# Read of the memory in layer 2: the rows' normalisation on ScalarE, and VectorE's reciprocal and maximum under one join

## The edit

ScalarE takes over the normalisation of the rows: `norm` of tile k+3 stands in its list behind the exponentials of tile k+1 and ahead of `take_p`. VectorE no longer has it. In VectorE's lap the reciprocal of the sums (`share`, with its wait for the readout) now stands ahead of the maximum, one join serves both, and the negation of the maximum and the product with `valid` follow together under a second join.

```diff
--- before.py
+++ after.py
@@ -2510,6 +2510,12 @@
                 act.sem_inc(e_ready, 2)
                 act.sem_inc(pt_ready, 1)
 
+                def norm(r, k):
+                    t = 4 * r + k
+                    at(act, tl.turned, t + 1)
+                    nc.scalar.activation(tl.xn[k % 2][:], flat(env.x[:, bass.ds(t, 1), :]), ACT.Identity, bias=env.nmr[:, bass.ds(t, 1)],
+                                         scale=env.rstd[:, bass.ds(t, 1)]).then_inc(tl.xn_ready, 1)
+
                 def exps(r, k):
                     t, u = 4 * r + k, k % 2
                     at(act, nm_ready, t + 1)
@@ -2532,9 +2538,14 @@
                         tl.take(act, r, k + 2)
                     if not last or t + 1 < NT:
                         exps(r, k + 1)
+                    if not last or t + 3 < NT:
+                        norm(r, k + 3)
                     take_p(r, k)
 
+                norm(0, 0)
+                norm(0, 1)
                 tl.take(act, 0, 0)
+                norm(0, 2)
                 tl.take(act, 0, 1)
                 exps(0, 0)
                 four_by_four(act, body)
@@ -2576,28 +2587,25 @@
                     t = 4 * r + k
                     last = isinstance(t, int)
                     scores_left, sums_left = not last or t + 1 < NT, not last or t > 0
-                    if not last or t + 3 < NT:
-                        tl.norm(vec, c, r, k + 3)
+                    if sums_left:
+                        share(r, k - 1)
                     if scores_left:
                         maximum(r, k + 1)
-                        c.join()
+                    c.join()
+                    if scores_left:
                         maximum_end(r, k + 1)
                     if sums_left:
-                        share(r, k - 1)
+                        share_end(r, k - 1)
                     c.join()
                     if scores_left:
                         vec.sem_inc(nm_ready, 1)
                     if sums_left:
-                        share_end(r, k - 1)
-                        c.join()
                         residual(r, k - 1)
                         c.join()
                         residual_end(r, k - 1)
                     if k == 0 or k == 4:
                         c.close()
 
-                for k in range(3):
-                    tl.norm(vec, c, 0, k)
                 maximum(0, 0)
                 c.join()
                 maximum_end(0, 0)
```

## The program it belongs to

```python
xn = _layernorm(x)                                   # (64, 256)
s = xn @ ctx.T / sqrt(256) + mask_bias               # (64, 64)
p = softmax(s, axis=-1)
x = x + (p @ ctx) * any_valid                        # residual
```

## Where the time went without the edit

| | before |
|---|---|
| device time, median of 3 | 3454.31 us (3453.85 to 3458.41) |
| the profiled execution | 3461.12 us, span 3459.3 us |
| the loop of the memory's read, first to last maximum | 1785.8 to 1885.4 us |
| VectorE busy, 1811.6 to 1824.5 us (four laps) | 7.83 us of 12.90 |
| ScalarE busy, the same stretch | 4.54 us of 12.90 |
| TensorE busy, the same stretch | 9.76 us of 12.90, granted clock 0.74 |

### One profiled run, no edit

How to read it: one execution, slowest core, us unless ns; L and a number is a source line. 1 busy time by engine, 2 the same in 40 slices (tenths; PEclk the granted TensorE clock), 3 DMA queues, 4 the chain that set the end, 5 groups by cost and what they waited for, 6 DMA issues and landing times. The chain is left out here.

```text
span 3459.3 us, 65793 instructions
## 1 busy us (share of the span) xinstructions
PE 2808.0 (81%) x21026; PEld 1983.8 (57%) x21027; DVE 1892.7 (55%) x3886; ACT 1432.1 (41%) x3183; POOL 865.2 (25%) x867
## 2 busy tenths in 40 slices
PE   1999999997889373699956559948638999999998
PEld 0344444443767252567644548738527888888886
DVE  7899999992652587521355521164663434444333
ACT  0677777776222352323223315513332333333332
POOL 3022222100001455120310060155322333322332
PEclk9999999998999797599977579979868999999999
DMA  6133333322401100311230024431132222222222
GB/s 193 37 106 108 100 102 107 106 56 76 135 0 51 30 28 7 125 53 61 69 131 0 8 96 137 122 92 51 41 116 92 73 75 66 71 74 71 74 74 64
DMA packets 255163, 266.55 MB, mean 77 GB/s; under 512 B 51011, under 2 KB 207328, under 8 KB 254966
## 3 DMA queue, kind: packets, MB, share of 16 engines
q1 hardware_dynamic: 245750, 238.84, 23.0%
q0 software_dynamic: 9216, 25.12, 2.1%
HBM read 184.69 MB, written 83.76 MB: 78 GB/s over the span
## 5 line engine op out<-in xcount | busy, mean ns | idle before, releaser
L683 DVE TENSOR_REDUCE l0a_mx<-l0a_ps_a 128x4 f32<-128x1024 f32 x512 | 597.2, 1217 | 57.8 <-PE l0a_ps_a L559 51.3
L648 ACT ACTIVATE l0a_pr<-l0a_ps_e 128x512 f32<-128x512 f32 x1024 | 534.3, 600 | 116.3 <-PE l0a_ps_e L570 116.1
L3597 POOL TENSOR_TENSOR x_res<-x_res,l3f_wb 128x512 f32<-128x512 f32 x192 | 249.1, 1297 | 655.5 <-ACT x_res L3560 574.0
L3646 DVE TENSOR_TENSOR x_res<-x_res,l3f_ps_u 128x512 f32<-128x512 f32 x192 | 132.2, 688 | 370.2 <-POOL x_res L3597 370.2
L570 PE MATMUL l0a_ps_e<-l0a_q,l0a_k 128*128 128x256 bf16 x2048 | 325.1, 277 | 4.9 <-ACT l0a_pr L648 4.9
L3566 ACT ACTIVATE l3f_hh<-x_res 128x512 fp32r<-128x512 f32 x192 | 121.4, 632 | 443.5 <-DVE x_res L3646 443.5
L3463 PE MATMUL l3f_ps_g<-l3f_xt,l3e_gate 128*128 128x512 f32 x1152 | 303.3, 399 | 0.0
L3463 PE MATMUL l3f_ps_u<-l3f_xt,l3e_up 128*128 128x512 f32 x1152 | 294.4, 391 | 0.0
L586 PE MATMUL l0a_ps_m<-l0a_pr,l0a_v 128*20 128x256 f32 x4096 | 272.4, 384 | 0.1
L570 PEld LDWEIGHTS l0a_ps_e<-l0a_q,l0a_k 128*128 128x128 bf16 x2048 | 146.4, 98 | 196.6 <-ACT l0a_pr L648 129.4
L3491 PE MATMUL l3f_ps_y<-l3f_hh,l3e_down 128*128 128x512 f32 x768 | 239.2, 393 | 18.3 <-DVE l3f_hl L3652 18.3
(11 more groups left out here) (542 smaller groups left out, 5105.7 us busy)
## 6 DMA issues: line engine op xcount, KB each, us to landing
l3f_wb<-l_token_weights SPq DMA_DIRECT2D x128, 192.0 KB, 2.8
l3f_wb<-l_token_weights SPq DMA_DIRECT2D x128, 128.0 KB, 3.0
l0a_q<-l0a_qs SPq DMA_DIRECT2D x128, 96.0 KB
l0a_k<-l0a_ks SPq DMA_DIRECT2D x128, 96.0 KB
slots_in<-zero SPq DMA_DIRECT2D x1, 10240.0 KB, 33.1
l2e_xi<-slots_in SPq DMA_DIRECT2D x80, 128.0 KB, 2.1
slots_out<-l2e_yo SPq DMA_DIRECT2D x80, 128.0 KB, 1.7
l3f_wb<-l_token_weights SPq DMA_DIRECT2D x128, 64.0 KB, 2.6
```

Source lines behind the costliest of these rows:

```text
L648: nc.scalar.activation(pr[(i % 2) * G + g][:], ps_e[n % EB][:], ACT.Exp).then_inc(e_done, 1)
L683: nc.vector.tensor_reduce(mx[t % 2][:, :, 2 * gp:2 * gp + 2, i].rearrange("p c g -> p g c"), ps_a[gp][:], AX.X, ALU.max).then_inc(a_free, 1)
L3597: nc.gpsimd.tensor_tensor(h(n), h(n), wb[n % 2][:], ALU.mult).then_inc(m_done, 1)
L3646: nc.vector.tensor_tensor(h(n), h(n), ps_u[n % 2][:], ALU.mult).then_inc(h_done, 1)
```

## Timing with the edit

The kernel now needs 1.3% more time.

The changed kernel took 3501.98 us (median of 4 runs, 3494.68 to 3505.96) against 3456.36 us (3453.85 to 3460.19) of the kernel before on the same chip: a ratio of 1.0129, 95% interval 1.0107 to 1.015, so 45.6 us more.

What follows compares the result with a forecast made beforehand. It took the loop as bound by TensorE, VectorE and ScalarE taking turns: 4.36 us a lap, some 5.5 us with TensorE slow, taken as 4.7 us, 1.5 us more for about 28 laps. +42 us gives 3496 us, range 3478 to 3518.

Steps and rivals of the forecast that it cites:

- The three engines take turns instead of overlapping: In the 32-tile pipeline: TensorE's whole lap, VectorE's reciprocal and maximum, ScalarE's exponentials and norm follow one another, 4.36 us.
- Both halves of the change matter, the norm's place most: In each lap: norm queued behind exponentials on ScalarE, VectorE's maximum only after the readout wait; no separate sizes.
- The sum of 4.36 us for a lap with TensorE quick: One lap: TensorE 2.27, maximum, reciprocal and joins about 0.86, exponentials 0.37, hand-over 0.27, norm 0.59 us.
- the hand-over from norm to turn: Between the norm's end and TensorE's turn in a lap: 0.27 us, read from the kernel before.
- TensorE's part: In a lap, from the turn to the end of the readout: 2.27 us with TensorE quick.
- The slow lap: A lap whose readout matmul pair takes 1.06 instead of 0.69 us: some 5.5 us.
- The mean lap and the count: In the pipeline of 32 tiles: 4.7 us a lap, 1.5 us more than before, for about 28 laps, +42 us.
- The statistics hide in VectorE's idle time: On VectorE, every fourth lap: the statistics of four tiles fit into its new idle time; no size given.
- The forecast for a norm that is ready in time: VectorE's lap about 2.6 us, 0.6 us less for 31 laps, kernel about 3435 us; chance of faster 0.05.

## Afterwards

### Why the prediction was right

The main cause of the 45.6 us is the place of the norm in ScalarE's list. It stands behind the exponentials of tile k+1, which are released behind the readout, the last work of TensorE's lap; TensorE's next lap begins with the turn of the rows that this norm makes. Readout, VectorE's reciprocal and maximum, exponentials, norm, turn and the next readout so form a ring in which each waits for the one ahead. Moving that one statement to the head of ScalarE's lap, with the same instructions on the same engines, took the kernel from 3501.98 to 3446.7 us. With the norm left in its place, but the exponentials released ahead of VectorE's wait for the readout, which cuts the ring at another joint, it took 3469.9 us.

Point by point:

- *The three engines take turns instead of overlapping.* Right. In a lap at a granted clock of 0.92 the steps add up to the lap with nothing beside them: VectorE 0.78 us, exponentials 0.36, norm 0.59, turn to the end of the readout 2.17, hand-overs 0.09, together 3.99 us from one reciprocal to the next. TensorE's matmuls waited 55.2 us for the norm, in 29 laps. The Trainium skill, PSUM — Partial Sum Buffer, section "Engine vs sequencer instructions", states that the queues of ScalarE, VectorE and GpSimd are strict FIFO. The trace agrees: the norm of a tile started at 1815.95 us, 0.36 us after the exponentials ahead of it, though its input rows were there and its buffer was free a whole lap of TensorE earlier.
- *Both halves of the change matter, the norm's place most.* The prediction named the norm's place and VectorE's wait ahead of the maximum in one breath. With the norm's move alone the kernel took 3486.26 us (30 us more than before), with VectorE's new order alone 3455.87 us (no difference), with both 45.6 us more. So the new order costs nothing by itself and lengthens the ring once it exists, by the maximum that then stands inside it.
- *The size of a lap.* The sum of 4.36 us for a lap with TensorE quick was too large: 3.99 us were measured in the lap just added up, 3.78 to 4.31 in the seven quick laps. The term that was most mis-sized is the hand-over from norm to turn, forecast as 0.27 us from VectorE's old norm; it was 0.05 us in this lap and in 15 laps of 28, and 0.20 to 0.26 in the other 13. TensorE's part was 2.17 instead of 2.27. The slow lap was forecast as 5.5 us and measured as 5.26 to 5.46.
- *The mean lap and the count.* 4.7 us for about 28 laps were taken, +42 us. The ring is in 28 laps indeed, but they took 5.04 us each on average, and the whole loop of 31 laps became 51.4 us longer. That the total came out so close (3496 forecast, 3501.98 measured) is partly luck: the profiled execution was also 8.2 us shorter outside the loop, within the spread from kernel to kernel. The mean was too low because more laps ran at the lower clock: 21 of the 28 laps took 5.26 us or more, at a granted clock of 0.50 to 0.52, while a mean of 4.7 between 4.36 and 5.5 us stands for three slow laps in ten. Over the loop 0.58 was granted, against 0.80 before, and in the lap from 1818.80 to 1824.06 us it was 0.50, TensorE's level of 1.2 GHz, after TensorE had sat idle for 1.82 us ahead of the turn in this lap and in the one before. In that lap turn to readout took 3.45 us and in the one before it, mostly at 2.4 GHz, 2.17 us. If every lap had taken 3.99 us, the loop would be 31 x (3.99 - 3.21) = 24 us longer; the other 27 us come, by this estimate, from the laps at the lower clock. That the ring's idle time is what lets the clock fall is argued, not shown: no run held the clock up with the ring in place, and in the quick lap TensorE came back from the same 1.82 us without work at full clock. The Trainium skill, TensorE: Matmul & The Clock Gate, Part 1, states that "the default state is throttled, and activity releases the throttle." Over the loop the rows go that way: 0.58 was granted under the ring, where TensorE waited 1.9 us on average ahead of a turn, and 0.93 where the norm stood first and TensorE's wait in a quick lap was 0.55 us (25.7 us in the whole loop, for ScalarE's copy of the turned exponentials). Lap by lap they do not, as the quick lap shows.
- *The statistics hide in VectorE's idle time.* Right, but for one lap: in the changed kernel VectorE's reciprocal waited for the readout 31 times (92.6 us), and only once did the statistics hold it longer than the readout, by some 0.12 us.
- *The forecast for a norm that is ready in time: a faster kernel, about 3435 us.* The direction was right and the size was not. With the norm first the kernel took 3446.7 us and a lap 2.96 us on average instead of 2.6. Quick laps did take 2.51 us, but a lap with the statistics took 4.30 us, with VectorE's reciprocal waiting for them in 7 laps; and in the others VectorE waited for the readout, 29.5 us in all: TensorE and the chain through VectorE and ScalarE limit the lap where VectorE's own work no longer does.

### What to carry to other kernels

An operation moved to a less busy engine is paid at its place in that engine's list: ask what stands ahead of it there, what that waits for, and who asks for the result first. Where the way round from consumer to producer goes through every engine, no engine's share of busy time tells the lap (ScalarE was busy 34% of it); add the ring up from one lap of the timeline. An operation whose inputs are ready early belongs ahead of the waits of its lap, not behind them.

### What the runs showed of the hardware that was not expected

The same lap of the changed kernel took 3.99 us or 5.26 us, with the difference wholly in TensorE's part (2.17 or 3.45 us). The granted clock was 0.92 in the stretch of the first and 0.50 in that of the second:

```profile
1814.80:1818.80 4.00, 2.17 (x12) 1.37 (x12) 1.14 (x6) 1.71 (x5) 0.40 (x1) 0.92 0.00 0
1818.80:1824.06 5.26, 3.44 (x12) 2.38 (x12) 1.14 (x6) 1.71 (x5) 0.40 (x1) 0.50 0.00 0
```

TensorE did the same work in both stretches, in 2.17 and 3.44 us of busy time. So the ring cost twice here: once for the waiting, and once in the 21 laps of 28 that took 5.26 us or more. The fall does not simply follow a wait. In finer stretches the clock was 0.50 from 1809.35 to 1814.77 us and 1.00 from 1816.59 to 1817.60, straight behind 1.82 us without work; it fell while TensorE worked without a pause (0.76 from 1817.60 to 1818.76), and stayed at 0.50 through the next lap. What decides the level from lap to lap, these runs do not show.

An activation of 128 x 256 with a scale and a bias from SBUF took 588 ns on ScalarE, where VectorE's form of it took 412 ns. Yet its result could reach TensorE sooner: in 15 laps of 28 the turn started 0.05 us behind the norm's end (0.20 to 0.26 us in the others), with the semaphore raised by the instruction itself. In a lap of the kernel before it was 0.27 us (1811.12 to 1811.39), where VectorE joined its chain first and raised the semaphore by an instruction of its own. No run separates the engine from the way of raising.
